# One expert-sorted list of 23 tiles for the second expert layer, and a first message chunk in three parts

## The diff under test

The two lists become one, sorted by expert, of (2 * 1280 + 4 * 127) // 128 = 23 tiles. `once` starts as a copy of x, which two transfers make early; every slot fetches its base row from `once` after the row written by the slot before it has landed, writes its sum back to `once`, and also normalizes the sum into a buffer of its own (NORM), which goes to `x_mid` one turn later; the write of a node's second slot is the one that stays. The buffer of the biased row is now that of AGN. In the message stage the first chunk is multiplied in parts of four, two and two tiles, and half of the second chunk's path offsets are loaded ahead of the second part.

```diff
-TR = (NP + 3 * (P - 1)) // P
-SLOTS = RANKS * TR
+SLOTS = (RANKS * NP + NE * (P - 1)) // P
...
-    AGN, AGT, OWT, BIASED = small[:, 0, :], small[:, 1, :].rearrange("p (k n) -> p k n", k=KT), small[:, 2, :].rearrange("p (k n) -> p k n", k=KT), small[:, 3, :]
+    AGN, AGT, OWT, NORM = small[:, 0, :], small[:, 1, :].rearrange("p (k n) -> p k n", k=KT), small[:, 2, :].rearrange("p (k n) -> p k n", k=KT), small[:, 3, :]
+    BIASED = AGN
...
-        for rank in range(RANKS):
-            body(rank * TR, 0, rank - 1 if rank else None)
-            body(rank * TR + 1, 1, rank)
-            with eng.Fori(1, TR // 2 - rank) as turn:
-                body(rank * TR + turn * 2, 0, rank)
-                body(rank * TR + turn * 2 + 1, 1, rank)
-        body(SLOTS - 2, 0, RANKS - 1)
-        body(SLOTS - 1, 1, RANKS - 1, True)
+        body(0, 0, False)
+        body(1, 1, True)
+        with eng.Fori(1, SLOTS // 2) as turn:
+            body(turn * 2, 0, True)
+            body(turn * 2 + 1, 1, True)
+        body(SLOTS - 1, 0, True, True)
...
+        sp.dma_start(dram["once"][0:N, :], dram["x"]).then_inc(x_copied, 16)
+        sp.dma_start(dram["once"][N:NP + 1, :], dram["x"][0:NP + 1 - N, :]).then_inc(x_copied, 16)
...
-            nc.gpsimd.indirect_dma_start(out=dram["once"] if j < TR else dram["x_mid"], out_offset=bass.IndirectOffsetOnAxis(ap=LIST[:, j, 2:3], axis=0),
-                                         in_=BASE[:, j % 2, :], in_offset=None).then_inc(row_stored[j % 2], 16)
+            nc.gpsimd.indirect_dma_start(out=dram["once"], out_offset=bass.IndirectOffsetOnAxis(ap=LIST[:, j, 2:3], axis=0),
+                                         in_=BASE[:, j % 2, :], in_offset=None).then_inc(row_stored, 16)
+        def write_normalized(j):
+            pool.wait_ge(norm_ready, j + 1)
+            if j > 0:
+                pool.wait_ge(norm_stored, 16 * j)
+            nc.gpsimd.indirect_dma_start(out=dram["x_mid"], out_offset=bass.IndirectOffsetOnAxis(ap=LIST[:, j, 2:3], axis=0),
+                                         in_=NORM, in_offset=None).then_inc(norm_stored, 16)
         def base(j):
-            if j > 1:
-                pool.wait_ge(row_stored[j % 2], 16 * (j // 2))
-            if j == TR:
-                pool.wait_ge(row_stored[1], 16 * (TR // 2))
-            fetch(BASE[:, j % 2, :], dram["x"] if j < TR else dram["once"], j, 0, base_loaded)
+            if j > 0:
+                pool.wait_ge(row_stored, 16 * j)
+            fetch(BASE[:, j % 2, :], dram["once"], j, 0, base_loaded)
...
+        pool.wait_ge(x_copied, 32)
         base(0)
         for j in range(SLOTS):
             if j + 1 < SLOTS:
...
                 pool.wait_ge(own_ps, j)
                 fetch(OWN[:, (j + 1) % 2, :], dram["hidden"], j + 1, 1, own_loaded[(j + 1) % 2])
             if j > 0:
+                if j > 1:
+                    write_normalized(j - 2)
                 write(j - 1)
                 base(j)
...
+        write_normalized(SLOTS - 2)
+        write_normalized(SLOTS - 1)
+        pool.wait_ge(row_stored, 16 * (SLOTS - 1))
+        pool.wait_ge(norm_stored, 16 * SLOTS)
...
-                nc.vector.scalar_tensor_tensor(row, BIASED, mine[:, 3:4].bitcast(F32), row, ALU.mult, ALU.add).then_inc(row_ready if rank == 0 else made, 1)
+                nc.vector.scalar_tensor_tensor(row, BIASED, mine[:, 3:4].bitcast(F32), row, ALU.mult, ALU.add).then_inc(row_ready, 1)
             def spread():
+                dve.wait_ge(row_ready, j + 1)
+                dve.sem_inc(waited_v, 1)
+                nc.vector.bn_stats(STATS[:, :], row).then_inc(made, 1)
+            def mean():
                 made_by(3)
-                nc.vector.bn_stats(STATS[:, :], row).then_inc(made, 1)
-            def mean():
+                nc.vector.bn_aggr(MV[:, :], STATS[:, :]).then_inc(made, 1)
+            def variance():
                 made_by(4)
-                nc.vector.bn_aggr(MV[:, :], STATS[:, :]).then_inc(made, 1)
-            def variance():
-                made_by(5)
                 nc.vector.tensor_scalar(RSTD[:, :], MV[:, 1:2], EPS, None, ALU.add).then_inc(var_ready, 1)
             def inverse():
-                dve.wait_ge(std_ready, j - TR + 1)
+                dve.wait_ge(std_ready, j + 1)
                 dve.sem_inc(waited_v, 1)
                 nc.vector.reciprocal(RSTD[:, :], RSTD[:, :]).then_inc(made, 1)
             def normalized():
-                made_by(6)
-                nc.vector.tensor_scalar(row, row, MV[:, 0:1], RSTD[:, 0:1], ALU.subtract, ALU.mult).then_inc(row_ready, 1)
-            return [biased, above, added], [spread, mean, variance, inverse, normalized] if rank else []
+                made_by(5)
+                if not isinstance(j, int) or j > 0:
+                    dve.wait_ge(norm_stored, j * 16)
+                    dve.sem_inc(waited_v, 1)
+                nc.vector.tensor_scalar(NORM, row, MV[:, 0:1], RSTD[:, 0:1], ALU.subtract, ALU.mult).then_inc(norm_ready, 1)
+            return [biased, above, added], [spread, mean, variance, inverse, normalized]
...
+            sums, norms = finish(j - 1, 1 - half) if before else ([], [])
...
-            if before is not None:
+            if before:
+                dve.wait_ge(row_ready, j)
+                dve.sem_inc(waited_v, 1)
...
-                if isinstance(j, int) and j == TR:
+                if not isinstance(j, int):
                     pe.wait_ge(w_loaded[NE - 1], 64)
...
-        sp.wait_ge(x1_loaded[0], 16 * (G // 2))
+        sp.wait_ge(x1_loaded[0], 16 * (G // 4))
...
-        for j in [*range(G // 2, G), *range(G // 2)]:
+        for j in [*range(G // 2, G), *range(G // 4, G // 2), *range(G // 4)]:
             nc.gpsimd.indirect_dma_start(out=X1[0][0:EP, j, :], out_offset=None, in_=dram["x_mid"],
-                                         in_offset=bass.IndirectOffsetOnAxis(ap=keep["src"][0:EP, j:j + 1], axis=0)).then_inc(head_loaded if j >= G // 2 else x1_loaded[0], 16)
+                                         in_offset=bass.IndirectOffsetOnAxis(ap=keep["src"][0:EP, j:j + 1], axis=0)).then_inc(head_loaded if j >= G // 2 else middle_loaded if j >= G // 4 else x1_loaded[0], 16)
...
-        dve.wait_ge(x1_loaded[0], 16 * (G // 2))
-        multiply(0, 0, off, slice(0, G // 2)).then_inc(products_ready, 1)
+        next_rows = [dve.alloc_register(f"next_off{j}") for j in range(PC)]
+        def load_next_rows():
+            dve.load(next_rows, keep["path"][0:1, 2 * PC:3 * PC])
+        def load_next_paths():
+            regs = [dve.alloc_register(f"path_off{next(made)}") for _ in range(PC)]
+            dve.load(regs, keep["path"][0:1, 3 * PC:4 * PC])
+            return [dve.snap(r, True, min_val=0, max_val=D - EXT) for r in next_rows + regs]
+        load_next_rows()
+        dve.wait_ge(middle_loaded, 16 * (G // 4))
+        multiply(0, 0, off, slice(G // 4, G // 2))
+        dve.wait_ge(x1_loaded[0], 16 * (G // 4))
+        multiply(0, 0, off, slice(0, G // 4)).then_inc(products_ready, 1)
```

More of the change, by code:

```diff
@@ L144, in experts_stage @@
     CH = sb("CH", [P, RANKS, NE, NT])
-    CH16 = sb("CH16", [P, RANKS, NE, NT], BF16)
+    CH16 = sb("CH16", [P, NE, NT], BF16)
     SPREAD, PACKED = INVB[:, 0:NT * ET], INV[0:1, NT * ET // 2:]
     spare = AG1[:, 2 * D:]
-    PLACE, TOTAL = (spare[:, i * RANKS * NE * NT:(i + 1) * RANKS * NE * NT].rearrange("p (r e t) -> p r e t", r=RANKS, e=NE) for i in range(2))
-    RUN = spare[:, 2 * RANKS * NE * NT:2 * RANKS * NE * NT + RANKS * NE * (NT + 1)].rearrange("p (r e t) -> p r e t", r=RANKS, e=NE)
+    PLACE, TOTAL = (spare[:, i * NE * NT:(i + 1) * NE * NT].rearrange("p (e t) -> p e t", e=NE) for i in range(2))
+    RUN = spare[:, 2 * NE * NT:2 * NE * NT + NE * (NT + 1)].rearrange("p (e t) -> p e t", e=NE)
     spread = SPREAD[0:1, :].rearrange("p (w g k) -> p w g k", w=NT, k=G)
@@ L153, in experts_stage @@
     weight = PACKED[0:1, NT * NG:NT * NG + G]
-    OFF = sb("OFF", [P, RANKS, NE])
-    STEPS = sb("STEPS", [P, TR])
+    OFF = sb("OFF", [P, NE])
+    STEPS = sb("STEPS", [P, SLOTS])
     HROW = sb("HROW", [P, NE])
@@ L163, in experts_stage @@
     ENTRY = sb("ENTRY", [P, RANKS, NT, 8], I32)
-    SLOT = sb("SLOT", [1, RANKS, TR, NE])
+    SLOT = sb("SLOT", [1, SLOTS, NE])
     EXPERT = sb("EXPERT", [1, 2, SLOTS + 1], I32)
@@ L196, in experts_stage @@
     near_read, nearT_ps, nearT_read = sem("near_read"), sem("nearT_ps"), sem("nearT_read")
-    slot_ps, slot_read, row_ready, row_stored = sem("slot_ps"), keep["slot_read"], sem("row_ready"), [sem(f"row_stored{i}") for i in range(2)]
+    slot_ps, slot_read, row_ready, row_stored = sem("slot_ps"), keep["slot_read"], sem("row_ready"), sem("row_stored")
+    norm_ready, norm_stored, x_copied = sem("norm_ready"), sem("norm_stored"), sem("x_copied")
     slot_bias = [sem(f"slot_bias{i}") for i in range(2)]
@@ L279, in sync_program @@
                 sp.wait_ge(slot_read, j - 1)
-            if j >= TR + 2 and j < TR + 2 + G:
-                t = j - TR - 2
```

(82 more changed lines are left out.)

## The program it belongs to

```python
def sage_conv(h, W_l, b_l, W_r):
    aggr = segment_sum(h[src], dst, n) * inv_deg
    return aggr @ W_l + b_l + h @ W_r
gates = softmax(x @ gate_W + gate_b)
top_v, top_i = top_k(gates, 2)
for e in range(4):
    h = relu(sage_conv(x, Wl[e, 0], bl[e, 0], Wr[e, 0]))
    expert_out[e] = relu(sage_conv(h, Wl[e, 1], bl[e, 1], Wr[e, 1]))
x = layernorm(x + sum over the two chosen experts of top_v * expert_out)
contrib = coef * x[src].reshape(-1, 16, 32)[:, i1] * edge_attr.reshape(-1, 16, 32)[:, i2]
edge_out = zeros.at[:, i3].add(contrib)
x = layernorm(x + zeros.at[dst].add(edge_out))
```

## Baseline

| what | value |
|---|---|
| median of 3 runs | 1505.34 us (1503.49 to 1506.33) |
| the profiled execution: own time, span | 1502.6 us, 1500.9 us |
| PE busy | 1402.6 us (93%) |
| DVE busy | 954.9 us (64%) |
| ACT busy | 540.3 us (36%) |
| POOL busy | 396.2 us (26%) |
| granted TensorE clock, mean | 0.977 |
| share of PE in the chain that ended last | 83% |

### Its profile

How to read it: one execution, slowest core, us unless ns; L and a number is a source line. 1 busy time by engine, 2 the same in 40 slices (tenths; PEclk the granted TensorE clock), 3 DMA queues, 4 the chain that set the end, 5 groups by cost and what they waited for, 6 DMA issues and landing times.

```text
span 1500.9 us, 26747 instructions
## 1 busy us (share of the span) xinstructions
PE 1402.6 (93%) x5927; PEld 754.2 (50%) x5938; DVE 954.9 (64%) x2521; ACT 540.3 (36%) x1106; POOL 396.2 (26%) x331
## 2 busy tenths in 40 slices
PE   7999999999999899998999389999999999999990
PEld 4998775544444455565555134444444444444430
DVE  7999735422100466666777577777776767677777
ACT  3012002201000456565564422234243534544473
POOL 0000013000000134432222574553453334433300
PEclk9999999999999999999999699999999999999995
DMA  4000103353021434333443355454355445543501
GB/s 147 0 0 0 57 10 124 142 193 123 35 91 43 155 131 136 127 115 120 144 150 106 100 160 148 137 161 142 120 160 143 128 117 149 149 130 115 166 15 69
DMA packets 96795, 167.24 MB, mean 111 GB/s; under 512 B 36398, under 2 KB 36649, under 8 KB 96685
## 3 DMA queue, kind: packets, MB, share of 16 engines
q1 hardware_dynamic: 50877, 90.07, 17.7%
q0 software_dynamic: 45696, 75.84, 17.6%
q10 hardware_dynamic: 112, 0.20, 0.0%
HBM read 139.83 MB, written 26.07 MB: 111 GB/s over the span
## 4 chain that ended last, share of the span: by engine, by line
PE 83%; DMA 5%; ACT 3%; issue 3%; DVE 3%; POOL 2%; DVEq 1%; ACTq 0%; SPq 0%; POOLq 0%
PE ps L1527 36%; PE ps L952 18%; PE ps L1009 8%; PE ps L871 7%; PE ps L994 5%; PE ps L898 3%; DMA AROW<-counts,LIST 2%; DMA shared_kept<-in_edge_attr 2%; ACT SUM L1441 2%; PE ps L970 1%; PE ps L922 1%; DVE ROW L1274 1%; PE ps L872 1%; POOL shared_kept L314 1%; PE ps L1043 1%
## 5 line engine op out<-in xcount | busy, mean ns | idle before, releaser
L1527 PE MATMUL ps<-PR,S 125*128 125x512 f32 x1352 | 597.9, 601 | 29.8 <-ACTq L1369 23.0
L1527 PEld LDWEIGHTS ps<-PR,S 125*128 125x128 f32 x1352 | 248.5, 191 | 339.9 <-issue 339.9
L1203 DVE TENSOR_TENSOR PR<-X,X 125x256 f32 (+1 forms) x656 | 219.3, 410 | 81.9 <-PE ps L1528 75.2
L1203 DVE TENSOR_TENSOR PR<-X,shared_kept 125x256 f32 x640 | 218.8, 416 | 78.8 <-PE ps L1528 71.4
L1174 POOL DMA_INDIRECT X<-x_mid,IDX x152 | 246.6, 1622 | 57.9 <-issue 40.5
L743 DVE TENSOR_TENSOR RL<-H,RH 128x512 fp32r<-128x512 f32 x240 | 156.3, 684 | 91.2 <-ACT RH L421 80.0
L1009 PE MATMUL ps<-W,shared_kept 128*128 x384 | 183.5, 600 | 1.3 <-ACT shared_kept L440 1.1
L724 DVE TENSOR_TENSOR AG<-ps,BB 128x512 f32<-128x512 f32 x40 | 27.6, 691 | 198.6 <-PE ps L952 198.4
L952 PE MATMUL ps<-W,shared_kept 128*128 128x512 f32 x320 | 140.8, 593 | 0.0
L952 PE MATMUL ps<-W,XT 128*128 128x512 f32 x320 | 140.6, 592 | 0.0
L410 ACT ACTIVATE H<-AG 128x512 f32<-128x512 f32 x40 | 25.3, 633 | 262.7 <-DVE AG L724 262.7
(11 more groups left out here) (229 smaller groups left out, 1247.9 us busy)
## 6 DMA issues: line engine op xcount, KB each, us to landing
shared_kept<-in_edge_attr SPq DMA_DIRECT2D x10, 2000.0 KB
X<-in_edge_attr SPq DMA_DIRECT2D x9, 2000.0 KB
hidden<-H SPq DMA_DIRECT2D x40, 256.0 KB, 2.0
W<-in_Wl SPq DMA_DIRECT2D x8, 1024.0 KB, 7.0
W<-in_Wr SPq DMA_DIRECT2D x8, 1024.0 KB, 8.9
BB<-in_bl SPq DMA_DIRECT2D x28, 256.0 KB, 4.4
counts<-H SPq DMA_DIRECT2D x10, 640.0 KB, 2.9
ROW<-x_mid SPq DMA_DIRECT2D x1, 2560.0 KB, 9.8
```

The source lines that it names most:

```text
L1203: ins = nc.vector.tensor_tensor(PR[c % 2][0:EP, tiles, j * EXT:(j + 1) * EXT], X1[half][0:EP, tiles, bass.ds(off[j], EXT)], X2[half][0:EP, ...
L1527: nc.tensor.matmul(bank, onehot, PR[c % 2][0:EP, j, :], start=False, stop=True, skip_group_check=True)
```

## Forecast, written ahead of the run

The prediction took TensorE to bound the second expert layer. Its terms, 13.3 us for a slot, 5 us for AROW waits and 1.5 us for the tail, summed to 20 us, so 1485 us, range 1480 to 1493.

## Measured

New time over old: 1.0088, so slower.

The changed kernel took 1518.05 us, the median of 4 runs (1516.97 to 1520.7), against 1505.59 us before: a ratio of 1.0088 (95% interval 1.007 to 1.0105), so it is slower by 12.5 us.

A forecast was written before the change was run, and what follows sets the result against it.

The forecast's parts named there:

- One slot less: Second expert layer, bounded by TensorE: one slot of 24 leaves the path, about 13.3 us gained.
- most of the wait for the count rows (AROW) gone: Second expert layer: TensorE's 8.1 us wait for AROW, in 7 slots, should mostly go, 5 us gained.
- 1.5 us from the serial tail of the expert layer: End of the expert layer: the last base row is fetched during the last slot, about 1.5 us gained.
- Nothing counted for the message stage's first chunk in three parts: Message stage start: products begin earlier, but the next group's edge rows end last, 27.63 us after the last head gather.
- The sum of 20 us: Whole kernel: 13.3 + 5 + 1.5 = 20 us gained, so 1485 us; chance of faster 0.93.
- AROW late by 1.5 us in each slot: Expert layer: serial store and fetches delay AROW in 22 slots, 33 us lost against 15 gained, 1523 us; slower overall 0.04.

## Review

### Why the prediction was wrong: the message loop's code moved

The cause of the slower time is the place of VectorE's code, not the work that was changed. In the message stage VectorE runs a loop over groups of edges, the message loop. The change makes VectorE's program ahead of it 224 instructions shorter. The loop, 290 instructions as before, then lies so that VectorE stands still behind each of its 8 branches back, for 7.6 to 8.2 us behind the first three and 43.2 us behind all eight, where it waits for no data. The stretches in which it stands are called holes here; a turn of the changed kernel has two, one behind the branch and one behind the loop's 6th instruction. With 16 idle instructions put at the start of VectorE's program (memsets of one column, in time in which it waits), and nothing else changed, the holes were gone and the same kernel took 1484.13 us instead of 1518.05 us. That is 33.9 us for the place of the code. The kernel before became 27.5 us slower by 8 such instructions (1530.94 against 1503.39 us), which shows that it had stood only a few instructions, at most 8, from a loss of the same kind. And with 4 such instructions in the changed kernel the second hole of a turn moved from behind the loop's 6th instruction to behind its 2nd; that kernel took 1537.51 us.

In the holes code is fetched: the DMA queue of kind instruction moved two packets in each hole of the turn that starts at 888 us, and over the kernel 40 more than with the 16 instructions (126 against 86). The Trainium skill, "Runtime: NRT & Kernel Launch", section "Instruction fetch mechanics", says that most engines hold two 16 KiB blocks of 256 instructions each, and that a taken branch to a target outside them waits for a fetch. The traces agree: the first hole lies behind such a branch (888.4 to 892.8 us), and the second keeps its place in the code to the instruction. By this rule of the Trainium skill a loop of 290 fits if it lies in two blocks and not if it touches three; as an estimate from the 256 of that section and from the place of the second hole, the changed loop lies across three and the old one ended about 4 instructions short of a third. The same estimate puts the loop into two blocks in the changed kernel with 16 instructions ahead and in the one with the list of 23 tiles alone (the split taken back), whose loop starts 33 instructions earlier, and into three in the changed kernel with 4 ahead and in the old one with 8, and holes stand in just those traces in which it is three. The runs bound the margin of the old kernel only by the 8.

How 43 us of VectorE's holes become 34 us can be read from TensorE. In 840 to 1470 us it stood idle 31.0 us ahead of the message matmuls, against 5.1 us with the 16 instructions. It was also busy longer over the kernel, 1399.1 against 1389.5 us for the same number of matmuls, 7.5 us of it in the message matmuls (608.5 against 601.0 us): after a hole the granted clock is lower, 0.80 on average in 895 to 910 us and 0.77 in 1030 to 1045 us, of which TensorE worked 9.1 and 10.1 us, a mix of the levels 1.2 and 2.4 GHz, where the kernel with the 16 instructions shows 1.00 in both. The two differences are 25.9 + 9.6 = 35.5 us, against 34.7 us between the spans.

Point by point:

- One slot less, put at 13.3 us, and most of the wait for the count rows (AROW) gone, put at 5 us: right in kind and a little small. VectorE began to add the bias of the last slot 21.0 us earlier (809.81 instead of 830.83 us), and TensorE's waits for AROW fell from 8.1 to 1.5 us. A slot kept its 13.23 us with the store's landing now waited for.
- 1.5 us from the serial tail of the expert layer, since the last base row comes early: this did not come about. The row was in time, and the normalized row was ready 1.0 us sooner after the bias (5.3 against 6.3 us), but GpSimd then took 1.68 us to start its write instead of 0.27, for which no trace shows a cause. From the bias to the first gather it is 11.1 us, against 10.65.
- Nothing counted for the message stage's first chunk in three parts: right for the work. With that split taken back and the list of 23 tiles kept, the kernel took 1482.46 us; the whole change without the holes took 1484.13 us.
- The sum of 20 us, so 1485 us: this is the step that failed, by a term that it left out. The message stage was summed as if what is outside the edit kept its time. From the first gather to the end of the span it took 694.3 us instead of 659.4, 34.9 us more; with the 16 idle instructions it took 661.4 us. The sum held for the kernel whose loop lies well, 1484.13 us, in part by luck: the first two terms gave 2.7 us more than their 18.3, and the tail lost 0.4 us instead of gaining 1.5.
- AROW late by 1.5 us in each slot, 1523 us, named as the strongest way to a slower kernel: the time came out near that, but not by this way. AROW was late once, by 1.5 us.

### What to carry to other kernels

When an edit changes the length of an engine's program, look at the loops that stand behind it, also those that it doesn't touch: idle time on "issue" just behind a loop's back branch, with more instruction packets, was here code that was being fetched. A few idle instructions ahead of the loop are a cheap test, and here they were worth more (33.9 us) than the change itself (about 20 us). Two versions of a kernel with such a loop should be compared only with the loop well placed in both.

### What the runs showed of the hardware

- Behind the branch back of a badly placed loop of 290 instructions VectorE stood idle 5.9 to 8.2 us in the first four turn starts of the changed kernel and 3.1 to 3.8 us in the last four. With 4 memsets more, where the 2.13 us load of the offsets fell behind the second hole, it was 9.8 to 10.5 us in the first three and 4.8 to 5.3 us in the others.
- The sequencer runs ahead of the engine: it took the back branch with eight products, 2.77 us of work, still to be done. In the kernel before, whose loop lies well, it loads the next 32 offsets (2.1 us) while such products are worked off: from the branch at 908.6 us to the first product at 913.61 us VectorE's idle time is 1.74 us, and TensorE ended it. Loading 16 offsets took 1.10 us.
